# One of the two weight products of every third edge group, on GpSimd instead of VectorE

## The edit

For groups 5, 8, 11, 14, 17 and 20, VectorE writes only the product with the high part. GpSimd writes the product with the low part, as soon as the group's key one-hot is ready, and signals TensorE, which waits for both. GpSimd's flag reduction now stands behind its product for group 8.

```diff
+POOL_LOWS = [n for n in range(GROUPS_ALL - 1) if n >= 5 and n % GROUPS == 2]
...
-            pool.wait_ge(any_ready, 1)
-            nc.gpsimd.partition_all_reduce(any_all[:, :], any_p[:, :], 128, RMAX).then_inc(flag_max, 1)
+            def low_products(n):
+                g = n % GROUPS
+                pool.wait_ge(group_free, n - GROUPS + 1)
+                pool.wait_ge(key_ready, n + 1)
+                nc.gpsimd.tensor_tensor(oh_dst[:, g, 1].rearrange("p q (k j) -> p q k j", j=2),
+                                        oh_key[:, g].rearrange("p q (k j) -> p q k j", j=2),
+                                        w2[:, 1, n * GROUP:(n + 1) * GROUP, :].unsqueeze(2)
+                                        .to_broadcast([128, GROUP, KEYS // 2, 2]), ALU.mult).then_inc(low_ready, 1)
+
+            for n in POOL_LOWS:
+                low_products(n)
+                if n == POOL_LOWS[1]:
+                    pool.wait_ge(any_ready, 1)
+                    nc.gpsimd.partition_all_reduce(any_all[:, :], any_p[:, :], 128, RMAX).then_inc(flag_max, 1)
...
-                for part in range(2):
+                for part in range(1 if n in POOL_LOWS else 2):
...
+                if n in POOL_LOWS:
+                    pe.wait_ge(low_ready, POOL_LOWS.index(n) + 1)
```

More of the change, by code:

```diff
@@ L329, in graph_layer @@
         group_free, src_ready, key_ready, dst_ready = (sem(n) for n in ("group_free", "src_ready", "key_ready", "dst_ready"))
-        region_added = sem("region_added")
+        region_added, low_ready = sem("region_added"), sem("low_ready")
         full_ready, full_used, full_ps, full_added = (sem(n) for n in ("full_ready", "full_used", "full_ps", "full_added"))
```

## The program it belongs to

```python
xn = _layernorm(x)
msg = edge_weight[:, None] * xn[src]
agg = segment_sum(msg, dst, num_segments=N)
g = agg + (1.0 + eps) * xn          # then two linear layers, each with a batch norm
x = x + g_out + attention(xn)
x = x + top2_of_8_experts(_layernorm(x))
```

## Where the time went without the edit

| | |
|---|---|
| time, median of 3 runs | 219.8 us (218.62 to 220.63) |
| profiled execution, its own time | 219.03 us |
| its span | 216.6 us |
| granted TensorE clock, mean | 0.925 |
| TensorE busy | 179.6 us (83%) |
| VectorE busy | 129.1 us (60%) |
| ScalarE busy | 92.7 us (43%) |
| GpSimd busy | 65.1 us (30%) |

### One profiled run, no edit

One profiled execution on the slowest core, in us unless ns is written; L12 is line 12 of the kernel. 1 busy time (PEld: TensorE's weight loads), 2 busy tenths in 40 slices (PEclk: granted clock), 3 DMA queues, 4 the chain that ended last, 5 costly groups with the idle time before them and its releaser, 6 DMA issues.

```text
span 216.6 us, 4115 instructions
## 1 busy us (share of the span) xinstructions
PE 179.6 (83%) x1329; PEld 114.2 (53%) x1330; DVE 129.1 (60%) x375; ACT 92.7 (43%) x192; POOL 65.1 (30%) x76
## 2 busy tenths in 40 slices
PE   3879969998996989999696548789999999998520
PEld 2455424664553655577475545436667667655410
DVE  2776779989999795516647858562344444334200
ACT  3335473756473666101240431204675675574200
POOL 0188888000000000000000000511556564555532
PEclk9999988999999999999999855559999999999995
DMA  5859600000000000399900120122311242232430
GB/s 126 275 66 359 224 3 0 3 0 5 3 0 3 3 2 3 105 333 363 350 14 2 47 74 0 47 80 89 71 34 32 48 64 43 55 48 41 57 51 6
DMA packets 14329, 16.96 MB, mean 78 GB/s; under 512 B 2446, under 2 KB 11211, under 8 KB 14315
## 3 DMA queue, kind: packets, MB, share of 16 engines
q1 hardware_dynamic: 11195, 13.18, 19.1%
q0 software_dynamic: 2832, 3.51, 9.2%
q10 hardware_dynamic: 288, 0.07, 0.2%
HBM read 14.20 MB, written 3.12 MB: 80 GB/s over the span
## 4 chain that ended last, share of the span: by engine, by line
PE 29%; DMA 27%; DVE 26%; issue 12%; ACT 4%; POOL 1%; SPq 1%; POOLq 0%; DVEq 0%
DMA out_dram<-A_space,dest_i 22%; PE ps L1169 7%; DVE arena L772 4%; PE ps L1238 4%; PE ps L1224 4%; PE ps L1152 4%; DVE arena L763 3%; PE ps L1346 3%; DVE arena L758 2%; PE ps L1133 2%; DMA x2n_rows<-y 2%; DMA x_sb<-x_dram 2%; DVE ss L806 2%; ACT yT L567 1%; DMA gT<-x2n_rows,token_i 1%
## 5 line engine op out<-in xcount | busy, mean ns | idle before, releaser
L579 ACT ACTIVATE arena<-ps,ones_c 125x626 f32<-125x626 f32 x40 | 29.3, 782 | 18.8 <-PE ps L1152 18.7
L511 POOL DMA_INDIRECT out_dram<-A_space,dest_i x14 | 22.2, 1588 | 23.9 <-DMA out_dram<-A_space,dest_i 22.9
L1361 PE MATMUL ps<-arena,hT_uT 128*128 x112 | 26.9, 383 | 2.9 <-DVE A_space L1048 1.8
L1346 PE MATMUL ps<-arena,yT 128*128 x56 | 28.3, 631 | 1.1 <-DVE yT L1039 0.6
L666 ACT ACTIVATE hT_uT<-ps,cols_sb 128x128 f32<-128x128 f32 x56 | 16.0, 368 | 30.5 <-PE ps L1354 30.5
L495 POOL DMA_INDIRECT gT<-x2n_rows,token_i x1 | 1.3, 1297 | 87.7 <-DVE token_i L1014 87.7
L1361 PEld LDWEIGHTS ps<-arena,hT_uT 128*128 128x128 f32 x112 | 20.2, 190 | 6.1 <-issue 3.9
L772 DVE TENSOR_TENSOR arena<-arena,w 128x630 f16<-128x630 f16 (+1 forms) x48 | 21.4, 485 | 0.0
L1152 PE MATMUL ps<-qkT 32*125 32x313 f32 x160 | 18.5, 480 | 2.0 <-ACT arena L579 2.0
L495 POOL DMA_INDIRECT qkT<-x2n_rows,token_i x16 | 15.7, 980 | 13.6 <-DMA out_dram<-acc 9.1
L1044 DVE COPY hT_uT<-ps 128x512 f32<-128x512 f32 x14 | 9.7, 690 | 16.7 <-PE ps L1346 16.7
(11 more groups left out here) (202 smaller groups left out, 270.8 us busy)
## 6 DMA issues: line engine op xcount, KB each, us to landing
arena<-fw_dram SPq DMA_DIRECT2D x16, 512.0 KB, 8.1
wqkv_sb<-wqkvT_dram SPq DMA_DIRECT2D x2, 384.0 KB, 4.9
x2n_rows<-y SPq DMA_DIRECT2D x5, 125.0 KB
out_dram<-acc SPq DMA_DIRECT2D x1, 625.0 KB
gw_sb<-gw_dram SPq DMA_DIRECT2D x2, 256.0 KB
x_sb<-x_dram SPq DMA_DIRECT2D x2, 224.0 KB, 4.2
cst_sb<-cst_dram SPq DMA_DIRECT2D x1, 433.0 KB, 5.6
rows_sb<-rows_dram SPq DMA_DIRECT2D x1, 256.0 KB, 5.4
```

Source lines behind the costliest of these rows:

```text
L511: nc.gpsimd.indirect_dma_start(out=out[:, :], out_offset=bass.IndirectOffsetOnAxis(ap=dest_i[:, g:g + 1], axis=0), in_=y_all[:, g * C:(g + ...
L579: nc.scalar.activation(P[:, n % SLOTS, :, 0:HALF], ps[0:R, b:b + 2, 0:HALF], ACT.Square, bias=ones_c[0:R, 0:1]).then_inc(squares_ready, 1)
L1346: last = nc.tensor.matmul(ps[:, 0, 0:HID], xT_t[:, k, :], arena[:, bass.ds(e * EXPERT + k * HID, HID)], start=(k == 0), stop=(k == KC - 1))
L1361: last = nc.tensor.matmul(ps[:, 3, 0:C], hT_t[:, m, :], arena[:, bass.ds(e * EXPERT + (KC * HID + m * C), C)], start=(m == 0), stop=(m == ...
```

## Forecast, written ahead of the run

It took VectorE's time per group to set the pace from 40 to 85 us. A net 0.44 us in each of groups 8, 11, 14 and 20 made 1.8 us longer, so 221.5 us, range 219.0 to 223.8 us.

## Timing with the edit

Slower: a run takes 3.6% more time than it did.

The changed kernel takes 227.66 us (median of 4 runs, 226.98 to 228.14) beside 220.11 us before (218.62 to 220.63); the ratio is 1.0362, with a 95% interval of 1.0316 to 1.0407. It is slower by 3.6%, about 8 us (7.55 us between the two medians). The profiled span is 225.1 us beside 216.6. Ratios in this document leave out a few executions in which the chip's clock was disturbed, so a ratio can differ a little from what two medians give.

What follows compares the result with a forecast made beforehand.

Steps and rivals of the forecast that it cites:

- VectorE paces the stretch, and TensorE's waits are where a loss shows: From 40 to 85 us VectorE's time per group sets the pace; TensorE's waits of 0.94, 1.82, 0.58 us end on it.
- A product on GpSimd takes about 2.0 us: Groups 5, 8, 11, 14, 17, 20: 630 elements at about 2.8 ns each take about 2.0 us on GpSimd.
- It begins when the key one-hot is there, mostly in time for TensorE: In the six groups GpSimd's product starts once the key one-hot is there; TensorE comes one to two us later.
- a way to over 223 us: A GpSimd product much longer than 2 us makes TensorE wait for it, over 223 us; no separate chance given.
- GpSimd's work costs VectorE 0.88 us a group and saves 0.44: During GpSimd's 2.0 us per group VectorE loses 0.88 us against 0.44 saved: plus 0.44 us a group.
- Four groups times 0.44 are 1.8 us: Groups 8, 11, 14 and 20 stand in front of TensorE's waits: 4 x 0.44 = 1.8 us longer.
- If GpSimd does not slow VectorE, 218.0 us: Other side: without slowing on f16 operands, four groups give back 4 x 0.44 us of TensorE's waits; no separate chance given.

## Review

### Why the prediction was wrong

It forecast 221.5 us, a loss of 1.8 us inside a range up to 223.8, with a chance of 0.33 for more than 1% slower; the kernel took 227.66 us, 3.6% slower. The direction was right, the size and the main cause were missed. The step that failed is the one that had GpSimd begin each product as soon as its key one-hot is ready, mostly in time for TensorE: the product of group 11 began 6.8 us after that, behind a reduction that stands in the same queue.

The main cause is idle time of GpSimd that comes between an ordinary product and a reduction over the partitions, and again on the way back. The change put such a reduction between GpSimd's second and third product. GpSimd then sat idle 5.67 us ahead of the reduction and 7.42 us behind it; VectorE waited 2.68 us for the flag, and TensorE 7.87 us for the product of group 11. With all six products replaced by products of one element, and the reduction left between them, the kernel still took 227.25 us (ratio 1.0338 to the kernel before); with the reduction then replaced by a plain copy it took 221.06 us (1.0011). The Trainium skill, in "GPSIMD Engine Reference", section 2.1 Instruction dispatch, says that the first call to a freshly loaded GpSimd kernel pays a load of about 6 us that no instruction in the profile shows. The size agrees for the way to the reduction (5.67 to 5.84 us in four kernels); the way back to the ordinary product was longer, 6.70 and 7.42 us. That the idle time is such a load of code is an inference and not shown. The trace has no DMA packet at all in the second gap of the changed kernel (58.4 to 65.9 us), and in the first one packet of instructions, as the kernel without reduction and without gap has too. What the runs show is that the idle time comes with the reduction, on both sides of it, and goes with it.

Point by point:

- **VectorE paces the stretch, and TensorE's waits are where a loss shows.** Right for the kernel before, whose three waits of TensorE ended on VectorE. In the changed kernel the longest one, 7.87 us, ended on GpSimd.
- **A product on GpSimd takes about 2.0 us.** The mean was 1.93 us, but this is in part luck. With VectorE idle the product took 1.23 us, and what the others took above that (up to 3.58 us) came while VectorE was at work. The 0.66 us of a 168-element sum that the estimate was scaled from was itself a slow one: a sum of the same size took 0.54 us at 12.58 us in the same trace. The row used for one element was a sum too, not a product.
- **It begins when the key one-hot is there, mostly in time for TensorE.** This is the step that failed. For group 11 it began 6.8 us after its key one-hot (59.0 to 65.85 us). The argument priced GpSimd's arithmetic and left out that its queue also held another kind of instruction. The diff showed the reduction moved in between. The profile before showed no gap ahead of it, since 10.27 us of idle time covered it. The prediction did name a way to over 223 us, a product so long that TensorE waits for it. TensorE did wait, but for a product that began late: it took 1.23 us.
- **GpSimd's work costs VectorE 0.88 us a group and saves 0.44.** Right in its sign and nearly in size, in part by luck. The forecast had VectorE slowed over all of GpSimd's 2.0 us; in fact one instruction of VectorE stood still and the others ran as before. With the reduction put behind all products, the key one-hot behind each of products 8, 11 and 14 took 1.38 us and not 0.48: 0.90 lost, 0.40 saved.
- **Four groups times 0.44 are 1.8 us.** With the reduction put behind all products, groups 8, 11 and 14 gave 1.56 us by the next wait of TensorE. Group 20 gave nothing: the wait behind it was 0.30 us there and not 0.58. Missing from the sum is what a longer wait can do to the clock: with the products alone the granted clock fell behind a 2.47 us wait, and 56 matmuls took 5.8 us in place of 4.1.
- **If GpSimd does not slow VectorE, 218.0 us.** It does slow it; no kernel with products on GpSimd came out faster than the kernel before.

Part of the loss came back. While GpSimd stood idle, VectorE built ahead, so TensorE's wait for VectorE at the next attention half shrank from 1.82 to 0.21 us, and the product of group 11 took only 1.23 us, with VectorE idle. The parts are therefore not additive: from the start of VectorE's work on group 5 to the end of the attention, the reduction between six one-element products gave 6.25 us more, the six full products without it 3.2, and both together 7.92.

### What to carry to other kernels

An instruction moved to GpSimd costs its arithmetic plus whatever its place in GpSimd's queue costs. Look for a neighbour of another kind (a reduction over partitions beside elementwise work), and count 5.7 to 7.4 us, as measured here, for each change between the kinds. In these kernels such a change was free only where the queue was idle anyway, and it was over before the wait behind it ended: a reduction early in an idle stretch kept it off the path (ratio 1.0093, with four products behind it: the next product began 7.02 us after the reduction and 0.2 us after its own input), and one behind all six products did so too (1.0042). An idle engine in the shares is not a free one: six of these products left VectorE as busy as before.

### What the runs showed of the hardware

**GpSimd and VectorE block each other by whole instructions.** A product of one element took 0.18 us on GpSimd with VectorE idle, and 1.24 and 2.93 us while VectorE ran products and comparisons with both inputs in SBUF. The 2.93 us ended at 45.08 us, when VectorE's run of such instructions ended (45.0 us); the 1.24 us ended at 51.86 us, when VectorE had gone over to an instruction that reads PSUM (from 51.72 us). With the reduction replaced by a copy, that one-element copy took 3.64 us behind VectorE in the same way, up to 55.23 us, and VectorE's run ended at 55.18. The other way round, GpSimd's 630-element product took 1.23 us with VectorE idle and mostly 1.88 us otherwise, and one instruction of VectorE then took 1.38 us and ended 0.3 us after GpSimd's. The Trainium skill, in "SBUF — State Buffer", sections Who interferes with whom and Summary: rules for kernel authors, says that the two engines share a port pair as an exclusive lock, that the second to issue blocks fully, and that a VectorE instruction with two SBUF inputs contends with GpSimd's reads. The trace agrees, with one addition of these runs: several such VectorE instructions back to back kept GpSimd out over all of them, not over one.

**The clock behind an idle TensorE.** In the changed kernel the wait of 7.87 us was followed by a stretch at a granted clock of 0.70 (67.2 to 73.1 us), and 28 edge matmuls took 2.29 us in place of 1.31. Shorter waits had either outcome: behind 2.47 us of idle time the clock fell in one kernel (0.71 over the next 5.8 us), behind 2.48 us in another it did not. What decides between the two was not settled here.
